# A gated long-convolution layer with a ternary feed-forward block: token tiles loaded a step earlier, weight pieces between the norms, head and seam reordered, weights stored in 1 KB runs

**Profile.** How to read it: one execution, slowest core, us unless ns; L and a number is a source line. 1 busy time by engine, 2 the same in 40 slices (tenths; PEclk the granted TensorE clock), 3 DMA queues, 4 the chain that set the end, 5 groups by cost and what they waited for, 6 DMA issues and landing times.

```text
span 946.4 us, 10413 instructions; the slowest of 8 cores (908.3 to 946.4 us)
## 1 busy us (share of the span) xinstructions
PE 852.5 (90%) x3688; PEld 373.4 (39%) x3688; DVE 669.5 (71%) x844; ACT 667.5 (71%) x974; POOL 194.5 (21%) x247
## 2 busy tenths in 40 slices
PE   0768799979989999999769999999999999999975
PEld 0323243433334444443324444444444444444432
DVE  3865665665657877888666777878877787877752
ACT  4475265845678878786888777788777778877751
POOL 2113221222255455577610000000000000000000
PEclk9957788888999999999979999999999999999988
DMA  8869799898699989689913333333333323332322
GB/s 277 229 205 187 141 272 231 221 207 134 178 252 263 272 266 291 174 255 241 252 52 68 73 73 71 67 86 89 78 69 77 68 67 89 89 78 65 70 56 66
DMA packets 154857, 141.94 MB, mean 150 GB/s; under 512 B 124851, under 2 KB 124979, under 8 KB 154678
## 3 DMA queue, kind: packets, MB, share of 16 engines
q0 software_dynamic: 23472, 83.37, 30.9%
q1 hardware_dynamic: 131334, 57.91, 28.9%
HBM read 102.46 MB, written 12.58 MB: 122 GB/s over the span
## 4 chain that ended last, share of the span: by engine, by line
PE 71%; DMA 12%; DVE 6%; ACT 6%; issue 3%; POOL 2%; SPq 0%; DVEq 0%; ACTq 0%
PE ps L847 23%; PE ps L781 22%; PE ps L516 12%; DMA y2T<-y 6%; PE ps L613 5%; PE ps L586 4%; DMA stg<-b_in 2%; DVE Pb L336 2%; PE ps L564 2%; PE ps L561 2%; ACT xpo L333 1%; PE ps L502 1%; POOL stg L674 1%; DMA stg<-w_t 1%; DMA nw2r<-nw_r 1%
## 5 line engine op out<-in xcount | busy, mean ns | idle before, releaser
L781 PE MATMUL ps<-wq,xq1T 128*128 128x512 fp8e4 x1024 | 232.1, 383 | 6.0 <-DVE stat L823 6.0
L516 PE MATMUL ps<-Wg,xnT 128*128 128x512 bf16 x816 | 200.9, 404 | 5.1 <-DMA xnT<-xn 5.1
L781 PEld LDWEIGHTS ps<-wq,xq1T 128*128 128x128 bf16 x1024 | 101.0, 99 | 129.8 <-DVE xr L344 6.5
L516 PEld LDWEIGHTS ps<-Wg,xnT 128*128 128x128 bf16 x816 | 83.7, 103 | 116.7 <-issue 47.9
L847 PE MATMUL ps<-wq2a,xq2T 128*128 128x512 fp8e4 x512 | 117.0, 382 | 7.7 <-DMA xq2T<-xq2o 7.7
L336 DVE TENSOR_TENSOR t2f<-t2f,nw2r 128x1024 f32<-128x1024 f32 x64 | 78.3, 1223 | 53.6 <-ACT sqj L333 49.3
L139 POOL DMA_DIRECT2D stg<-w_t x128 | 71.5, 559 | 206.2 <-ACT stg L333 126.2
L847 PE MATMUL ps<-wq2b,xq2T 128*128 128x512 fp8e4 x512 | 113.1, 379 | 0.0
L333 ACT ACTIVATE r1s<-ps,ch 128x1024 f32<-128x1024 f32 x64 | 70.5, 1101 | 38.7 <-PE ps L781 38.7
L333 ACT ACTIVATE t2f<-r1s,asab 128x1024 f32<-128x1024 f32 x64 | 79.4, 1241 | 5.0
L613 PE MATMUL ps<-Wo,y2T 128*128 128x512 bf16 x256 | 66.5, 419 | 15.3 <-DMA y2T<-y 15.3
(11 more groups left out here) (95 smaller groups left out, 1108.4 us busy)
## 6 DMA issues: line engine op xcount, KB each, us to landing
stg<-w_t POOLq DMA_DIRECT2D x128, 512.0 KB, 7.0
wst<-W_in POOLq DMA_DIRECT2D x24, 512.0 KB, 6.0
xr<-x_own SPq DMA_DIRECT2D x16, 512.0 KB, 6.9
out<-outb SPq DMA_DIRECT2D x16, 512.0 KB, 2.6
sc_xp<-xpo SPq DMA_DIRECT2D x16, 256.0 KB, 8.0
xp<-sc_xp SPq DMA_DIRECT2D x16, 256.0 KB, 3.0
Wo<-W_out POOLq DMA_DIRECT2D x8, 256.0 KB, 18.2
stg<-k_t SPq DMA_DIRECT2D x2, 512.0 KB, 12.6
```

Of the source, the lines that this page charges most:

```text
L516: mm = op("tensor", (lambda h, c: lambda e: e.matmul(half(i, h), xnT[j % 3][:, c * 128:(c + 1) * 128], Wg[g][:, c * D + h * 512:c * D + (h ...
L781: mm = op("tensor", (lambda dc, h, o: lambda e: e.matmul(half(i, h), xq1T[t % 2][:, dc * 128:(dc + 1) * 128], wq1[:, o:o + 512], start=(dc ...
```

**Old kernel.**

| | before |
|---|---|
| median of 3 runs | 946.62 us (938.37 to 947.92) |
| the profiled execution's own time | 947.92 us |
| its span, slowest core (core 6) | 946.4 us, mean granted TensorE clock 0.935 |
| fastest core (core 5) | 908.3 us, mean granted clock 0.971 |
| PE / DVE / ACT / POOL busy | 852.5 / 669.5 / 667.5 / 194.5 us |
| DMA | 141.94 MB in 154857 packets |
| software queue (GpSimd) / hardware queue (SP) | 23472 packets, 83.37 MB / 131334 packets, 57.91 MB |

**Computes.**

```python
# attention part, B=4, T=4096, D=1024, kernel length 128
xn   = layernorm(x) * gamma + beta
proj = (xn @ W_in + b_in).reshape(B, T, 3, D)        # v, gate 1, gate 2
y = proj[:, :, 0]
for i, kern in enumerate((k0, k1)):
    y = fft_conv(y, kern) * proj[:, :, i + 1]
x = layernorm(x + (x + y @ W_out + b_out))
# feed-forward part, hidden 4096; weights to {-1,0,1}/scale, activations to 8 bit
weight_quant(w) = clip(round(w * s), -1, 1) / s,  s = 1 / mean(abs(w))
h = bitlinear(x, norm1_w, w1)                        # rmsnorm, quantise, matmul
h = act_scale * relu(h)**2 + act_bias
x = layernorm(x + bitlinear(h, norm2_w, w2))
```

**Patch.**

- x tiles have five buffers in place of four. `ln2(j)` then loads tile j+5, so a tile is loaded a step before the step that normalises it.
- Each layer norm becomes a generator; weight jobs run between its parts (`ln2(i - 2, (1, 1))`, `ln1(i + 2, (1, 1))`), and one `step` no longer takes job counts. As many jobs run in a step as before.
- The job ring has seven buffers in place of eight; the eighth lies over an x tile and is used near the end.
- Head: the order of the small loads, of `xload` and of `ln1(4)` changes; the filters' spectra are evicted by ScalarE in place of VectorE.
- Seam: the steps after the last tile become `last_step`, with another order of the up projections of tile 0, of `quant1_dve(1)` and of the residual; the last `ln2` goes behind the first `up` calls of the feed-forward loop.
- W_in, w1 and w2 lie in HBM as blocks of 256 columns, so that a piece of 128 x 1024 f32 is read in 512 runs of 1 KB in place of 128 runs of 4 KB.

```diff
+RUN = 256
-    W_in = din("W_in", [D, OPROJ])
+    W_in = din("W_in", [OPROJ // RUN, D, RUN])
-    w1_t = din("w1_t", [D, HID])
+    w1_t = din("w1_t", [HID // RUN, D, RUN])
-    w2_t = din("w2_t", [HID, D])
+    w2_t = din("w2_t", [D // RUN, HID, RUN])
...
-    xr = [A(f"xr{i}", [128, D], F32) for i in range(4)]
+    xr = [A(f"xr{i}", [128, D], F32) for i in range(5)]
...
-    tok_tp = dma("sync", tg[0][:], dram["c_trig_p"])
-    tok_ts = dma("sync", tg[1][:], dram["c_trig_s"])
     tok_bt = dma("sync", beta_s[:], beta_t)
     tok_gm = dma("sync", gamma_s[:], gamma_t)
+    tok_tp = dma("sync", tg[0][:], dram["c_trig_p"])
+    acc = (stg[0], stg[5], stg[6])
+    tok_bin = []
+    for g in range(3):
+        z = op("vector", (lambda g: lambda e: e.memset(acc[g][:], 0.0))(g))
+        tok_bin.append(dma("sync", acc[g][0:1, :], b_in[:, g * D:(g + 1) * D], (z,)))
+    tok_ts = dma("sync", tg[1][:], dram["c_trig_s"])
     tok_kT = [dma("sync", stg[3 + k_][:], kT_d[k_]) for k_ in range(2)]
     xload(0)
     xload(1)
     tok_ones = dma("sync", ones_sq[:], dram["c_ones_sq"])
-    acc = stg[5:8]
-    tok_bin = []
-    for g in range(3):
-        z = op("vector", (lambda g: lambda e: e.memset(acc[g][:], 0.0))(g))
-        tok_bin.append(dma("sync", acc[g][0:1, :], b_in[:, g * D:(g + 1) * D], (z,)))
     tok_hm = dma("sync", hm_s[:], hm)
+    def runs(buf):
+        return buf[:].rearrange("p (a c) -> p a c", a=1024 // RUN)
+    def piece_of(w, r, c):
+        n = 1024 // RUN
+        return w[c * n:(c + 1) * n, r * 128:(r + 1) * 128, :].rearrange("a p c -> p a c")
...
-        tok_wst[p] = dma("gpsimd", wst[p % 8][:],
-                         W_in[c * 128:(c + 1) * 128, g * D:(g + 1) * D], after)
+        tok_wst[p] = dma("gpsimd", runs(wst[p % 8]), piece_of(W_in, c, g), after)
...
-        tok_K[k_] = op("vector", lambda e: e.tensor_copy(Ktab[k_][n][:], ps[i][:]), (mm,))
+        tok_K[k_] = act(Ktab[k_][n][:], ps[i][:], ACT.Identity, (mm,))
...
-    jbuf = [k % 8 for k in range(96)]
+    ring = (1, 2, 3, 4, 0, 5, 6)
+    jbuf = [ring[k % 7] for k in range(96)]
...
-        jload[k_] = dma("gpsimd", stg[b][:], w_piece(w, n)[0], (F(f"stg{b}"),))
+        jload[k_] = dma("gpsimd", runs(stg[b]), w_piece(w, n)[0], (F(f"stg{b}"),))
...
-    def ln2(j):
-        t = ln_stats("2", j, xr[j % 4], xpo, (tok_r[j], F("xpo")))
-        t = ln_norm("2", j, xr[j % 4], xpo, t)
-        free[f"xr{j % 4}"] = t
-        if j + 4 < NALL:
-            xload(j + 4)
+    def ln2(j, between=(0, 0)):
+        b = xr[j % 5]
+        parts = ln_parts("2", j, b, xpo, xpo, (tok_r[j], F("xpo")))
+        for k in between:
+            next(parts)
+            work(k)
+        free[f"xr{j % 5}"] = t = next(parts)
+        if j + 5 < NALL:
+            xload(j + 5)
...
-        if NHALO <= i - 2 < NALL:
-            ln2(i - 2)
...
-        work(w_a)
+        if NHALO <= i - 2:
+            ln2(i - 2, (1, 1))
+        else:
+            work(2)
+        work(2)
         if i + 2 < NALL:
-            ln1(i + 2)
+            ln1(i + 2, (1, 1))
...
-        work(w_b)
...
+    def last_step():
+        i = NALL
+        f2 = conv_fwd(1, y1[(i - 2) % 2], y1[(i - 1) % 2], tok_y1[i - 2], tok_y1[i - 1])
+        free[f"y1_{i % 2}"] = f2[1][1]
+        residual(i - 2)
+        p2 = conv_prod(1, f2)
+        free["t2f3"] = F("K1")
+        up_mm(0, 1, rot()[0])
+        up_act(0, 1)
+        gate2(i - 1, *conv_inv(p2))
+        quant1_dve(1)
+        up_dve(0, 0)
+        ln2(i - 2)
+        up_mm(0, 2, rot()[0])
+        up_act(0, 2)
+        up_dve(0, 1)
+        up_mm(0, 3, rot()[0])
+        up_act(0, 3)
+        project_out(i - 1)
+        work(3)
+        residual(i - 1)
+        up_dve(0, 2)
+        up_dve(0, 3)
...
+        if s == 1:
+            ln2(NALL - 1)
```

More of the change, by code:

```diff
@@ L232, in build_nc @@
     stg = [A(f"stg{i}", [128, 1024], F32) for i in range(3)]
-    stg7 = A("stg7", [128, 1024], F32)
     o_wq1 = ar.cur
@@ L265, in build_nc @@
     ar.cur = o_wq2
-    stg += [A(f"stg{i}", [128, 1024], F32) for i in range(3, 7)] + [stg7]
+    stg += [A(f"stg{i}", [128, 1024], F32) for i in range(3, 7)]
     ar.cur = o_free + 8 * D * 2
@@ L299, in build_nc @@
     t2f[0], t2f[1] = (A(f"t2f{i}", [128, D], F32) for i in range(2))
-    ar.cur = o_xr + 2 * D * 4
-    r1s = [A(f"r1s{i}", [128, D], F32) for i in range(2)]
+    r1s = []
+    for i, k in enumerate((4, 0)):
+        ar.cur = o_xr + k * D * 4
+        r1s.append(A(f"r1s{i}", [128, D], F32))
+    ar.cur = o_xr + 3 * D * 4
+    stg.append(A("stg7", [128, 1024], F32))
     ar.cur = o_xn
@@ L376, in xload @@
     def xload(j):
-        tok_x[j] = dma("sync", xr[j % 4][:], xsrc(j), (F(f"xr{j % 4}"),))
-    tok_tp = dma("sync", tg[0][:], dram["c_trig_p"])
-    tok_ts = dma("sync", tg[1][:], dram["c_trig_s"])
+        tok_x[j] = dma("sync", xr[j % 5][:], xsrc(j), (F(f"xr{j % 5}"),))
     tok_bt = dma("sync", beta_s[:], beta_t)
     tok_gm = dma("sync", gamma_s[:], gamma_t)
+    tok_tp = dma("sync", tg[0][:], dram["c_trig_p"])
[5 more added lines that the diff above has]
+    tok_ts = dma("sync", tg[1][:], dram["c_trig_s"])
     tok_kT = [dma("sync", stg[3 + k_][:], kT_d[k_]) for k_ in range(2)]
@@ L435, in rsqrt, with ln_parts, ln1 @@
         return act(dst, tmp, ACT.Exp, (a,), scale=-0.5)
-    def ln_stats(pre, j, buf, sink, after):
+    def ln_parts(pre, j, buf, dst, sink, after):
         nmu, sq, lv, rs, nmr = (ln[pre][:, 5 * j + i:5 * j + i + 1] for i in range(5))
         a = act(sink[:], buf[:], ACT.Identity, after, scale=-1.0 / D, accum_out=nmu)
+        yield
         b = act(sink[:], buf[:], ACT.Square, (a,), bias=nmu, accum_out=sq)
+        yield
         b = rsqrt(lv, rs, sq, D, eps5, b)
[L442 to L450, removed]
+        b = act(nmr, nmu, ACT.Identity, (b,), scale=rs)
+        yield act(dst[:], buf[:], ACT.Identity, (b,), scale=rs, bias=nmr)
+    def ln1(j, between=(0, 0)):
+        x, n, T = xr[j % 5], xn[j % 2], xnT[j % 3]
+        parts = ln_parts("1", j, x, n, n, (tok_x[j], F(f"xn{j % 2}")))
+        for k in between:
+            next(parts)
+            work(k)
+        tok_xn[j] = next(parts)
         if j < NHALO:
-            free[f"xr{j % 4}"] = tok_xn[j]
-        tok_xnT[j] = dma("sync", xnT[j % 3][:].rearrange("p (j r) -> p j r", j=8), xn[j % 2][:],
+            free[f"xr{j % 5}"] = tok_xn[j]
+        tok_xnT[j] = dma("sync", T[:].rearrange("p (j r) -> p j r", j=8), n[:],
                          (tok_xn[j], F(f"xnT{j % 3}")), transpose=True)
@@ L489, in bias @@
         free[f"ps{i}"] = tok_beff[g]
-        free[f"stg{5 + g}"] = mm
+        free[f"stg{(0, 5, 6)[g]}"] = mm
         if g == 2:
@@ L623, in residual @@
         i, mm = out_ps[j]
-        b = xr[j % 4]
+        b = xr[j % 5]
         tok_r[j] = stt(b[:], b[:], 2.0, ps[i][:], OP.mult, OP.add, (mm, tok_xadd[j]))
@@ L631, in w_piece @@
             c, dc = divmod(n, 8)
-            return (w1_t[dc * 128:(dc + 1) * 128, c * 1024:(c + 1) * 1024],
+            return (piece_of(w1_t, dc, c),
                     wq1[:, dc * HID + c * 1024:dc * HID + (c + 1) * 1024])
-        return (w2_t[n * 128:(n + 1) * 128, :],
+        return (piece_of(w2_t, n, 0),
                 (wq2a, wq2b)[n // 16][:, (n % 16) * D:(n % 16 + 1) * D])
@@ L641, in build_nc @@
     jobs += [("round", 1, n) for n in range(32)]
-    jbuf = [k % 8 for k in range(96)]
+    ring = (1, 2, 3, 4, 0, 5, 6)
+    jbuf = [ring[k % 7] for k in range(96)]
     for n in range(32):
-        may = [0, 1, 2, 7] + [b for b in (4, 5, 6) if n < 4 * (b - 3)]
+        may = [0, 1, 2] + ([7] if n >= 17 else []) + [b for b in (4, 5, 6) if n < 4 * (b - 3)]
         jbuf.append(min(may, key=lambda b: max([-1] + [k for k, x in enumerate(jbuf) if x == b])))
@@ L671, in whole @@
         if kind == "round" and k_ not in tok_u:
-            assert tok_scale[w]
+            assert tok_scale[w] and jload[k_]
             b = stg[jbuf[k_]]
@@ L906, in bias_out, with step @@
         tok_xadd[j] = op("gpsimd", lambda e: e.tensor_tensor(
[L907 to L916, removed]
+            xr[j % 5][:], xr[j % 5][:], bo[:], OP.add), (tok_xn[j], tok_boh))
+    def step(i, mean=None):
+        f2 = conv_fwd(1, y1[(i - 2) % 2], y1[(i - 1) % 2], tok_y1[i - 2], tok_y1[i - 1])
+        free[f"y1_{i % 2}"] = f2[1][1]
+        if NHALO <= i - 2:
             residual(i - 2)
@@ L919, in step @@
             mean_a(mean)
[L920 to L927, removed]
+        p2 = conv_prod(1, f2)
+        proj_gate(i, 1)
+        if mean is not None:
+            mean_b(mean)
         if i == NALL - 2:
@@ L931, in step @@
                                (F("xnT0"),)))
+            free["stg7"] = F("xr3")
         if i == NALL - 1:
             xp_load(1)
[L934 to L947, removed]
-        if NHALO <= i - 2 < NALL:
-            ln2(i - 2)
[L950 to L953, removed]
-        work(w_a)
+        gate2(i - 1, *conv_inv(p2))
+        if NHALO <= i - 2:
+            ln2(i - 2, (1, 1))
+        else:
```

(66 more changed lines are left out.)

**Estimate beforehand.** TensorE was taken to bound the kernel once the token-tile loop runs well. Savings of 18 us in the loop, 8 in the head and about 6 in the seam sum to 32: 946.6 less 32 is about 914 us, range 892 to 946.

**Effect.** Change in run time: +1.5%.

The changed kernel takes 965.79 us (median of 12 runs) beside 949.16 us of the kernel before: ratio 1.0153, 95% interval 1.0083 to 1.0222. It is slower by about 15 us. The forecast was 914 us, in a range of 892 to 946 us. (Disturbed executions are left out of all ratios; of the kernel with tokens in the same step and 4 KB runs one run alone was undisturbed, and in the profile of its neighbour with 1 KB runs cores 4 to 7 were disturbed, so that cores 0 to 3 are read there.)

A forecast was written before the change was run, and what follows sets the result against it.

The forecast's parts named there:

- The loop: 18 us forecast: Loop over token tiles: 10 of TensorE's 15.3 us wait for y2T to go, plus about 8 us from the clock.
- shorter runs, between which a transpose should get its turn sooner: Loop: loads cut into shorter runs let y2's transpose in sooner; part of the 10 us off TensorE's y2T wait.
- earlier token loads: Loop: tiles loaded a step ahead, against ScalarE's 54.6 us wait for them; part of the 10 us.
- loads that come evenly: Loop: weight pieces spread between the norms so that loads come evenly; part of the 10 us.
- a clock that rises earlier: Loop: TensorE's clock rises earlier, 0.84 against 1.00, for about 8 us.
- The head: 8 us forecast: Head: b_in row sent earlier and filter evictions off VectorE; 8 of the row's 18.53 us transfer to go.
- The earlier b_in row: Head: b_in row goes ahead of filters and first tiles, no longer holding back the sums; part of the 8 us.
- 6 us were forecast for the seam: Seam: the reordering should return about 6 us; no profile row priced it.
- forecast as untouched: Feed-forward half: not touched by the change, no gain or loss counted.
- The rival named in the prediction: Loop: issue at 2 us adds some 130 us to GpSimd, which sets the pace; about 975 us, slower's chance 0.16.
- a lower DMA rate: Loop: shorter runs could also lower the DMA rate, with the same slowing effect; no separate size or chance.

**Why the prediction was wrong.**

The main cause of the slowdown is the 1 KB layout of the weights in the changed order. With 4 KB runs and all else as changed, the kernel takes 0.9888 of the time before; with the 1 KB runs 1.0153. That is 2.7% (1.0153 / 0.9888), shown by one constant, though on chips that may differ. On one chip, the kernel with 1 KB runs and the changed loop (and the filters' spectra back on VectorE in the head) took 952.7 us, and the kernel with 4 KB runs 929.3 us; from the first output projection to the 14th, the stage called loop here, they took 300.4 and 282.8 us (medians over the cores), of which TensorE stood idle 21.3 and 10.2 us. The rest of the change by itself gains 1.1% (0.4 to 1.9%).

- **The loop: 18 us forecast, 8.7 us lost. The step that failed is "shorter runs, between which a transpose should get its turn sooner".** The forecast was 10 us from this, from earlier token loads and from loads that come evenly, and 8 us from a clock that rises earlier. The loop became longer, from 295.5 to 304.2 us. The software queue shows 23472 packets with either layout, so no smaller unit stood between two turns of a transpose; only each 4096 B packet took longer, 180 ns in place of 159 (median, 140 to 430 us), and GpSimd's issue 772 ns in place of 559. With the 1 KB runs alone put on the old kernel, the transposes of y2 landed after a median of 5.3 us, as before. With the whole change the transposes came later: those of the normalised tile landed after a median of 12.8 us in place of 3.7, and TensorE's idle time in the loop, nearly all of it behind the transposes of y2 and of the normalised tile, went from 8.8 to 19.3 us.
- **The clock's 8 us did not come.** The granted clock in the loop was 0.941 before and 0.943 after. Idle time apart, TensorE's work in the loop comes to the same at full clock, an estimate from these numbers: (295.5 - 8.8) x 0.941 and (304.2 - 19.3) x 0.943 are 270 and 269 us. So the loop's loss is its idle time.
- **The tokens a step ahead removed their wait, but the loads did not come evenly.** ScalarE's 54.6 us of waiting for token tiles went. In its place stand 68.8 us of waiting for the residual: ScalarE is not what bounds the loop, and without its wait for x it sends a step's eight weight loads one after another, then waits for the residual, and for 11 us no load is issued. Ten loads lay beside 14 of 64 transposes of y2, which landed after 15.3 us in the mean; before the change one of 69 had as many as nine.
- **What the layout needs to do harm.** With 1 KB runs kept, putting back the jobs' places alone (1.0169) or the step of the token loads alone (1.0172) left the loss; with both put back the loop took 280.1 us, its idle time was 5.7 us in place of 19.3, and the ratio was 1.0055, although the seam was then 11 us longer than after the change. With one of the two put back the idle time stayed at 18.8 and 16.3 us, so either change of order is enough to keep the transposes late. That the layout does it was run for the jobs' change alone, where 4 KB runs bring the idle time from 16.3 to 11.0 us, and not for the tokens' change alone. The seam, 7 and 9.5 us longer in these two kernels, has its part in their totals. The burst of ten is not needed for it: with the tokens back in their step no transpose of y2 had more than seven loads beside it. Just how slower packets and either order add up to this idle time stays open.
- **The head: 8 us forecast, 8.7 us lost (128.4 to 137.1 us).** The earlier b_in row did what was expected: the spectra start at 18.6 in place of 28.4 us. But the head's end hangs on the last piece of W_in, whose buffers are freed by ScalarE's casts and VectorE's sums. It is mostly the new order and not the layout that lost the time: on one chip and with 1 KB runs, the old head took 122.6 us and the changed one 131.2. With the spectra put back on VectorE it took 127.7, and with 4 KB runs 130.0. The other 5 us or so were not taken apart.
- **The seam and the feed-forward part: near, from a guess.** 6 us were forecast for the seam, without a row that priced them; 8.5 us came (72.0 to 63.5 us), and the feed-forward part, forecast as untouched, gave 2.6 back (439.8 to 442.4 us; 442 to 443 us in every kernel with the reordered seam). With the old loop and eight job buffers beside the changed last step the seam took 65.0 us, so most of its gain comes from the reordering. With a ring of seven buffers it was short only with both loop changes in place: it took 70.5 us with the jobs in their old places, 73 us with the tokens in their old step, 74.9 us with both; and in the old kernel with 1 KB runs 82.1 us in place of 74.8.
- **The rival named in the prediction, some 2 us for an issue on GpSimd and so 975 us, was near by luck.** The issue did become dearer, by 213 ns and not by 1.4 us, and GpSimd, busy 227.5 of 954.7 us, did not set the pace. Its second half, a lower DMA rate, came as packets that took 13% longer; but the old kernel had the same packets with 1 KB runs and was not slower, so that alone is not the cause of 965.79 us.

Left open: why the same 1 KB runs made the old order 1.2% faster (0.9877; 0.8% by the medians). Its loop took 280.6 us at a clock of 0.987, beside 295.5 at 0.941 in the trace of before, but the chips may differ: on the chip of the 1 KB runs the kernel before and this one had the same mean clock over all their runs, 0.966, and the trace of before has 0.946. So the layout is not shown to have raised the clock. Single profiles of like loops also differ: with the old loop back and eight buffers the loop took 291.9 us, with seven 280.1.

**What to carry to other kernels.**

Before counting on a finer interleaving of transfers, look whether the packet count of the queue can change: here four times as many runs gave the same packets, each 13% slower. An engine that waits off the critical path may be spacing the transfers of everybody else; before its wait is removed, look at what it will issue at once, and what will lie beside it in the queues. Here the wait put back took the bursts away but not the loss, so a link that a trace suggests needs a run of its own. Measure a layout and an order apart and together: each gained about 1% here, and the two together lost 1.5%.

**What the runs showed of the hardware.**

- GpSimd's issue of a 512 KB load took 559 ns for 128 runs of 4 KB and 772 to 774 ns for 512 runs of 1 KB: 0.55 ns for each further run (213 / 384).
- Weight loads in runs of 1 KB that are adjacent in the destination left the queue's count at 23472 packets and raised the median of its 4096 B packets from 159 to 180 ns.
- A transpose of 256 KB landed in 3.1 us with three 512 KB weight loads in flight beside it at some time, and in 13.9 and 16.2 us with ten (slowest core of the changed kernel); over all its cores the 14 with ten took 15.3 us in the mean, and the 8 with ten loads in 4 KB runs 13.9 us.
